# Attention stage as loops, with one 512-wide value matmul set per key tile

**Profile.** How to read it: one execution, slowest core, us unless ns; L and a number is a source line. 1 busy time by engine, 2 the same in 40 slices (tenths; PEclk the granted TensorE clock), 3 DMA queues, 4 the chain that set the end, 5 groups by cost and what they waited for, 6 DMA issues and landing times. The chain is left out here.

```text
span 3595.8 us, 61697 instructions
## 1 busy us (share of the span) xinstructions
PE 3315.6 (92%) x24084; PEld 2233.4 (62%) x24085; DVE 2261.6 (63%) x3803; ACT 1669.6 (46%) x2064; POOL 432.3 (12%) x485
## 2 busy tenths in 40 slices
PE   5999999999999999969968999999999978299995
PEld 3544444444444444346658999999999977166663
DVE  4689999999999999546644344434443432155554
ACT  3267777777777777813312222222223212022223
POOL 1100000000000000021201111111111112522222
PEclk9779999999999999979989999999999986699998
DMA  3651222112112111030000000000000005222224
GB/s 134 169 120 31 35 40 32 31 31 56 31 37 39 31 31 18 6 124 1 0 26 3 4 4 3 4 4 4 4 3 4 4 14 213 77 43 44 44 45 119
DMA packets 95880, 149.78 MB, mean 42 GB/s; under 512 B 16608, under 2 KB 67040, under 8 KB 92256
## 3 DMA queue, kind: packets, MB, share of 16 engines
q1 hardware_dynamic: 82272, 129.46, 14.8%
q0 software_dynamic: 13440, 17.97, 3.0%
HBM read 99.53 MB, written 57.16 MB: 44 GB/s over the span
## 5 line engine op out<-in xcount | busy, mean ns | idle before, releaser
L528 DVE TENSOR_REDUCE top<-scores 128x1 f32<-128x512 f32 (+1 forms) x2080 | 1291.4, 678 | 54.9 <-PE scores L580 51.6
L508 ACT ACTIVATE probs<-scoresT 128x1024 f32<-128x1024 f32 x1024 | 1042.9, 1025 | 280.6 <-PE scoresT L598 271.6
L614 PE MATMUL outT<-probs,vstage 128*32 128x256 f32 (+1 forms) x7936 | 653.7, 402 | 0.0
L580 PE MATMUL scores<-kst,qst 48*128 48x512 f32 (+1 forms) x2080 | 506.9, 426 | 13.3 <-DVE top L528 6.0
L598 PE MATMUL scoresT<-qst,kst 49*128 49x512 f32 x2048 | 518.4, 500 | 0.6 <-ACT probs L508 0.5
L598 PEld LDWEIGHTS scoresT<-qst,kst 49*128 49x128 f32 x2048 | 193.8, 185 | 428.3 <-issue 371.8
L580 PEld LDWEIGHTS scores<-kst,qst 48*128 48x128 f32 x2080 | 348.7, 192 | 76.3 <-DVE top L528 69.9
L614 PEld LDWEIGHTS outT<-probs,vstage 128*32 128x32 f32 x7936 | 157.2, 108 | 249.8 <-issue 211.7
L1200 DVE COPY attn<-B 128x1024 f32<-128x1024 f32 x32 | 39.2, 1225 | 209.2 <-PE B L1325 209.2
L460 POOL COPY vstage<-values 128x272 f32<-128x272 f32 x32 | 13.6, 425 | 1277.1 <-PE outT L614 1277.1
L1744 POOL DMA_INDIRECT total_out<-m_y,m_x x72 | 111.7, 1552 | 338.4 <-DVE m_y L1806 317.0
(11 more groups left out here) (277 smaller groups left out, 5201.6 us busy)
## 6 DMA issues: line engine op xcount, KB each, us to landing
kst<-k_parts SPq DMA_DIRECT2D x192, 128.0 KB, 4.2
qst<-q_parts SPq DMA_DIRECT2D x192, 64.0 KB, 3.5
sorted_x<-in_pad SPq DMA_DIRECT2D x1, 9360.0 KB, 43.8
m_x<-sorted_x SPq DMA_DIRECT2D x72, 130.0 KB, 2.0
q_parts<-probs SPq DMA_DIRECT2D x16, 512.0 KB, 4.4
k_parts<-probs SPq DMA_DIRECT2D x16, 512.0 KB, 4.9
e_w<-in_L_ffn_W SPq DMA_DIRECT2D x2, 4096.0 KB, 21.0
xs<-in_L_attn_x SPq DMA_DIRECT2D x2, 2048.0 KB, 13.0
```

The lines of the kernel that those rows point to most:

```text
L508: nc.scalar.activation(probs[:, kt % RING, 1024 * half:1024 * half + 1024], scoresT[:, half], ACT.Exp).then_inc(p_ready, 1)
L528: v.reduce_max(top[:, par, c, n + (cols.start > 0), copy:copy + 1], scores[:, max_bank(k), cols], AX.X).then_inc(m_used, 1)
L580: nc.tensor.matmul(scores[:, max_bank(k), cols], qst[rows, j % RING, P * c:P * c + P], kst[rows, j % RING, 512 * n + cols.start:512 * n + ...
L614: last = nc.tensor.matmul(outT[32 * q:32 * q + 32, cols], mem.vstage[:, j % 2, kt, :], probs[:, kt % RING, 512 * q + cols.start:512 * q + ...
```

**Starting point.**

| what | value |
|---|---|
| median of 3 runs | 3582.44 us (3582.12 to 3597.57) |
| profiled execution, its own time | 3597.57 us |
| profiled execution, span | 3595.8 us |
| TensorE matmuls busy | 3315.6 us, 92% |
| VectorE busy | 2261.6 us, 63% |
| ScalarE busy | 1669.6 us, 46% |
| `scores` reductions (line 528), 2080 | 1291.4 us busy, mean 678 ns |
| exponentials (line 508), 1024 | 1042.9 us busy, mean 1025 ns |
| value matmuls (line 614), 7936 | 653.7 us busy |
| VectorE busy from 700 to 900 us | 194.27 of 200 us |
| TensorE matmuls busy from 700 to 900 us | 198.68 of 200 us |
| granted clock from 700 to 900 us | 1.00 |

**Task.**

```python
x = x + _pos_encoding(S, d, yellow)[None, :, :]
def proj(W, b):
    return (x @ W.T + b).reshape(B, S, N_HEADS, D_K).transpose(0, 2, 1, 3)
Q, K, V = (proj(Wq, bq), proj(Wk, bk), proj(Wv, bv))
logits = jnp.einsum('bhqd,bhkd->bhqk', Q, K) / scale
logits = logits * scale_matrix
attn = jax.nn.softmax(logits, axis=-1)
out = jnp.einsum('bhqk,bhkd->bhqd', attn, V) * (1.0 + yellow * eps_adaptive)
...
```

**Change tried.** The rounds of four pairs become a hardware loop on each engine: the first and the last round stay written out and the six between run in `Fori` (on SyncE in two loops, around the round in which the first batch is gathered), so that waits and addresses that depend on the round are computed in registers. The value matmuls of a key tile are issued as one set of four 512-wide ones instead of two sets of 256. The order on TensorE becomes: key scores of half 0, one block, value set, one block, key scores of half 1, two blocks. ScalarE copies the finished `outT` out after half 0 of the second key tile instead of after half 1.

```diff
--- before.py
+++ after.py
@@ -384,15 +384,17 @@
         ROUNDS = PAIRS // RING
         SHIFTS, STORES = 16 * 2, 16 * (QB + 1)
 
-        def rounds(body):
-            for r in range(ROUNDS):
+        def rounds(eng, body):
+            body(0)
+            with eng.Fori(1, ROUNDS - 1) as r:
                 body(r)
+            body(ROUNDS - 1)
 
         def is_last(r, j, of=PAIRS - 1):
-            return RING * r + j >= of
+            return isinstance(r, int) and RING * r + j >= of
 
         def is_first(r, j):
-            return r == 0 and j == 0
+            return isinstance(r, int) and r == 0 and j == 0
 
         block = ctx.enter_context(nc.Block())
 
@@ -439,7 +441,7 @@
                     s = RING * r + j
                     if not is_first(r, j):
                         store(s - 1, (j + 1) % 2)
-                    if s == HEADS:
+                    if isinstance(r, int) and s == HEADS:
                         gather(0)
                     if not is_last(r, j):
                         shift(s + 1, (j + 1) % RING)
@@ -448,7 +450,14 @@
                         sp.wait_ge(e_ready, 2 * TPB * (s + 1))
                         load(s + RING, j)
 
-            rounds(body)
+            half = HEADS // RING
+            body(0)
+            with sp.Fori(1, half) as r:
+                body(r)
+            body(half)
+            with sp.Fori(half + 1, ROUNDS - 1) as r:
+                body(r)
+            body(ROUNDS - 1)
             store(PAIRS - 1, (PAIRS - 1) % 2)
             gather(1)
             sp.wait_ge(cleared, 16)
@@ -476,7 +485,7 @@
                         wait(pool, pv_done, TPB * s)
                         stage(s + 1, j + 1)
 
-            rounds(body)
+            rounds(pool, body)
 
         @block.scalar
         def _(act):
@@ -507,12 +516,12 @@
                             act.wait_ge(e_ready, 2 * TPB * s + 2 * kt + half + 1)
                             nc.scalar.activation(probs[:, kt % RING, 1024 * half:1024 * half + 1024],
                                                  scoresT[:, half], ACT.Exp).then_inc(p_ready, 1)
-                            if kt == LAG - 1 and half == 1 and not is_first(r, j):
+                            if kt == LAG - 1 and half == 0 and not is_first(r, j):
                                 take_out(s - 1, (j + 1) % 2, 2 * r + (j - 1) // 2)
                             if kt == 13 and half == 0 and not is_last(r, j):
                                 cast_most(s + 1)
 
-            rounds(body)
+            rounds(act, body)
             take_out(PAIRS - 1, (PAIRS - 1) % 2, (PAIRS - 1) // 2)
 
         @block.vector
@@ -555,7 +564,7 @@
                             if k == OPS - 1:
                                 pair_max(s, at % 2)
 
-            rounds(body)
+            rounds(dve, body)
             dve.wait_ge(mem.heads_in[0], 16 * (1 + KD))
             v.reciprocal(mem.denom[:, 0], mem.denom[:, 0]).then_inc(mem.inverted, 1)
 
@@ -600,22 +609,19 @@
                                             qst[rows, j % RING, 512 * half:512 * half + 512], start=True, stop=True)
                 last.then_inc(e_ready, 1)
 
-            def weigh_values(s, j, kt, part):
-
-                if kt == 0 and part == 0:
-                    return
+            def weigh_values(s, j, kt):
+
+
                 if kt == 0:
                     pe.wait_ge(v_staged, s + 1)
 
                     wait(pe, o_copied, s)
                 pe.wait_ge(p_ready, 2 * TPB * s + 2 * kt + 2)
-                cols = slice(256 * part, 256 * part + 256) if kt else slice(0, 512)
                 for q in range(QB):
-                    last = nc.tensor.matmul(outT[32 * q:32 * q + 32, cols], mem.vstage[:, j % 2, kt, :],
-                                            probs[:, kt % RING, 512 * q + cols.start:512 * q + cols.stop],
-                                            start=kt == 0, stop=kt == TPB - 1 and part == 1)
-                if part == 1:
-                    last.then_inc(pv_done, 1)
+                    last = nc.tensor.matmul(outT[32 * q:32 * q + 32], mem.vstage[:, j % 2, kt, :],
+                                            probs[:, kt % RING, 512 * q:512 * q + 512],
+                                            start=kt == 0, stop=kt == TPB - 1)
+                last.then_inc(pv_done, 1)
 
             def max_step(s, r, j, k):
 
@@ -634,27 +640,23 @@
                 for j in range(RING):
                     s = RING * r + j
                     done = 0
-                    def maxima(slots):
-                        nonlocal done
-                        while done < slots * OPS // (4 * TPB):
+                    for n in range(4 * TPB):
+                        kt, item = n // 4, n % 4
+                        if item % 2 == 0:
+                            key_scores(s, j, kt, item // 2)
+                        elif item == 1 and kt >= LAG:
+                            weigh_values(s, j, kt - LAG)
+                        elif item == 1 and not is_first(r, j):
+                            weigh_values(s - 1, j - 1, TPB + kt - LAG)
+                        while done < (n + 1) * OPS // (4 * TPB):
                             more, k = 1 + (done + LEAD) // OPS, (done + LEAD) % OPS
                             if not is_last(r, j + more, PAIRS + (k <= TURN_AFTER)):
                                 max_step(s + more, r, j + more, k)
                             done += 1
 
-                    for kt in range(TPB):
-                        for half in range(2):
-                            key_scores(s, j, kt, half)
-                            maxima(4 * kt + 2 * half + 2)
-                            if kt >= LAG:
-                                weigh_values(s, j, kt - LAG, half)
-                            elif not is_first(r, j):
-                                weigh_values(s - 1, j - 1, TPB + kt - LAG, half)
-
-            rounds(body)
+            rounds(pe, body)
             for kt in range(TPB - LAG, TPB):
-                for part in range(2):
-                    weigh_values(PAIRS - 1, RING - 1, kt, part)
+                weigh_values(PAIRS - 1, RING - 1, kt)
 
 
 def normalise_rows(dve, v, ch, work, src, dst, eps, asked, answered, count):
```

**Forecast.** The prediction took TensorE to bound the attention stage, with VectorE close behind. It summed 3582 us, 20 us for the order on TensorE and 10 us for the loops to 3612 us, range 3535 to 3720.

**Effect.** The changed kernel takes 3674.75 us (median, 3670.55 to 3680.51) against 3582.28 us. It is 2.48% slower by the ratio of the mean times, with a 95% interval of the ratio from 1.0218 to 1.028; the ratios of the experiments are of means too. The profiled execution has a span of 3678.8 us against 3595.8 us, 83.0 us more.

What follows compares the result with a forecast made beforehand.

Steps and rivals of the forecast that it cites:

- +20 us for the order on TensorE: Attention stage: a key tile becomes 2.56 us instead of 2.52, which over 512 tiles adds 20 us.
- +10 us for the loops: All sequencers: 10 us net allowed for six turns of the loop and the waits and addresses with register values.
- the extra cost it gave to lone blocks: TensorE, attention: query scores alone beside the value set estimated at 0.27 us each, against 0.18 us each in pairs.
- TensorE sets the pace in the attention stage, with VectorE close behind: Attention stage: TensorE has no slack at 2.52 us per key tile; VectorE can't go below 2.35 us.
- one 512-wide value set takes 1.00 us instead of 2 x 0.57 us: TensorE, attention: merging the two value sets of a key tile saves 0.14 us per tile.
- the price on the array: TensorE, attention: a lone score block was estimated at 0.27 us, between 0.18 and the 0.36 of a pair.
- come less evenly: Attention stage: the blocks for the maxima were expected at less regular intervals; no time was given.
- the gap without value matmuls: TensorE, third tile of a pair: this gap was expected to go; no time was given.
- ScalarE has slack for the earlier copy: Attention stage: the earlier take-out lies on ScalarE, which has slack; no time was added for it.
- The way to the other side: Attention: lone query scores at no more than 0.20 us make a tile 2.42 us, giving 3531 us; faster had chance 0.25.

**Why the prediction had the direction right and the size wrong.**

The prediction said 3612 us, 0.8% slower; the kernel takes 3674.75 us, 2.5% slower. The time lies inside the stated range of 3535 to 3720 us and the direction came out, but both terms of the sum, +20 us for the order on TensorE and +10 us for the loops, were too small, and the first rested on a wrong mechanism. That the sign was right is in part luck: the extra cost it gave to lone blocks isn't there, and by the same sum cheap ones make the kernel faster.

The main cause of the slowdown is in two nearly equal parts. With only the new order and all rounds written out, the kernel took 3639.44 us (ratio 1.0144 to the kernel before, which took 3591.16 us in the runs beside it), and its pairs were 43.68 us apart instead of 41.85. The loops did the rest: in the traces the 29 steps between the pairs grew by 98.4 us, 52.9 us by the order and 45.5 us by the five branches back. The parts don't simply add up: in the old order the loops cost 53.6 us over the same steps.

- **That TensorE sets the pace in the attention stage, with VectorE close behind.** Right for the kernel before. It wasn't followed further: with so little slack, the order of the hand-overs between the two counts as much as the work of either.
- **That one 512-wide value set takes 1.00 us instead of 2 x 0.57 us.** Right: 887.91 to 888.91 us in the changed kernel.
- **That a score block standing alone costs 0.27 us of the array, so that a key tile becomes 2.56 us.** This step failed. With the value set split and the blocks apart, a block behind a value set delayed the key scores by 0.01 us, and a block ahead of one cost 0.33 us; that kernel took 3553.43 us, less than the kernel before (ratio 0.9909). In the changed kernel the key tile takes 2.70 us for another reason: the chain through the three PSUM banks, which the prediction didn't have. A block behind the value set starts; its reduction starts 0.54 us later; its bank comes free 0.74 us after that; only then can the block ahead of the next set start, 0.42 us later the set itself, and 1.00 us later the next block. 0.54 + 0.74 + 0.42 + 1.00 = 2.70 us, with neither engine full. While the long set runs, no new block can be issued, and three banks don't hold enough blocks to bridge it. Two runs bear this out against the price on the array. Putting the blocks back in pairs beside the merged set, which that price called faster (2.38 us per tile), gave 2.93 us and 3770.7 us. Letting VectorE read half the columns of each block, so that half of the maxima is left out, shortened each of the four reductions of a tile by 0.27 us and the tile by 0.26 us, to 2.44 us: one reduction per tile is on the path.
- **That the blocks for the maxima "come less evenly".** The prediction named it and gave it no time. It makes a regular tile 0.19 us longer (2.51 to 2.70 us), where the sum held 0.04 us. Sixteen times 0.19 is 3.0 us, more than the 1.83 us by which a pair grew: outside the regular tiles a pair lost 1.7 us before (41.85 less 16 x 2.51) and loses 0.5 us now. Part of that gain is the gap without value matmuls, which the prediction saw go and gave no time either: before, the two half steps up to the first value set took 2.50 us, no less than with both sets in them, and the one behind it 1.66 us instead of 1.25. The rest lies at the hand-over to the next pair, and no run isolates it.
- **That the loops cost 10 us, for their turns and their waits on register values.** This failed in size, 45.5 us against 10, and in its cause. The waits cost nothing visible: with loops alone, pairs within a round were 41.80 us apart against 41.85. The turns, five branches back and not six, cost 9.1 us each in the changed kernel: TensorE stands for 3.5 to 4.2 us with nothing but issue to wait for, and then runs at a granted clock of 0.50 for some 10 to 17 us. The trace has instruction fetches in each of the five stops, 4 packets in the 4 us of one of them against 4 in the 41 us ahead of it. The Trainium skill (Runtime: NRT & Kernel Launch, Instruction fetch mechanics) says that a taken branch whose target is outside the small window held by the sequencer has to fetch its target by DMA before it goes on. The fetches in the trace agree with that, but no run here separates fetching from other work at the branch. The Trainium skill (TensorE: Matmul & The Clock Gate, What's actually happening) also says that the array's clock follows how busy it has lately been. The trace agrees: the granted clock is 1.00 before the stop of 4.17 us and 0.50 after it.
- **That ScalarE has slack for the earlier copy.** The trace bears it out: the tile in which the copy runs takes 2.71 us, like its neighbours. It wasn't tried by itself.
- **The way to the other side, 3531 us if lone blocks were cheap.** Its condition, no more than 0.20 us for a block, was met: two cost 0.34 us, 0.17 each. The time still rose, since the chain through the banks holds a tile at 2.70 us where this way had 2.42. (Its 3531 us also leaves out the 10 us for the loops, and lies below the range.) With the value set left in two halves, the cheap lone blocks did pay: 3553.43 us.

Not settled: how a turn's cost divides among the engines. In the old order, with TensorE written out and the other four in loops, the kernel still took 3629.8 us (ratio 1.0131); ScalarE stopped for 1.86 us and VectorE for 2.43 us, and TensorE waited for them. With TensorE's loop as well it took 3647.95 us. By the medians TensorE's own branch adds 13 us of 57, by the traces 27 us of 54.

**What to carry to other kernels.**

Where an engine writes a ring of buffers for another in between long pieces of other work, follow one buffer around: write, reader's start, release, and the next write that must come before the long piece. If that loop is longer than the work of either engine, both idle, and one long piece can cost more than two short ones of greater total length: 2.70 us a tile with one set of 1.00 us, 2.48 with two of 0.57. A hardware loop around a stage in which three engines keep each other busy cost a stop at every turn, and TensorE's clock after it; waits on register values inside the loop cost nothing that showed.

**What the runs showed of the hardware.**

- At a branch back an engine stops without a wait that the profile shows: TensorE 3.02 us in the old order and 3.52 to 4.17 us in the new, VectorE 2.43 us, ScalarE 1.86 us. Instruction fetches fall into these stops.
- After such a stop TensorE's clock is 0.50 for 10 to 17 us in the changed kernel, and for 10 to 38 us with the loops alone. In a stretch at that clock a key tile takes 4.16 us instead of 2.70 us (value sets at 906.72 and 910.88 us).
- The key-score matmuls start 0.01 us after a score block issued just before them, and the two together take 0.35 us, where key scores alone take 0.33.
- The moment at which the clock first rises in the attention stage differs between the traces. In the stretch before the first pair's end the kernel before ran at half clock until 222 us, the changed kernel at full clock from 200 us:

```profile
200.00:222.00 22.00, 22.00 (x128) 7.00 (x120) 13.29 (x22) 10.49 (x11) 0.00 (x0) 0.50 0.99 225
```

```profile
200.00:231.00 31.00, 30.03 (x187) 11.44 (x186) 28.58 (x49) 22.54 (x25) 0.00 (x0) 1.00 0.86 179
```

The first line is of the kernel before, the second of the changed one. It is worth 12.2 us, and goes with neither order nor loops: kernels with the new order and no loops had their first pair done at 230.8 and 240.1 us, the one with loops alone at 232.0 us. Executions of one kernel differ as well: the kernel before took 3579.61 us at a mean granted clock of 0.957 and 3614.75 us at 0.945.
